# A four-block Flamingo-style layer: the low-rank stage takes its tables, its deviations and its neighbour's first tiles at other places

**Profile.** The page is one execution under the profiler, slowest core; times in us unless marked ns, Lnnn a source line. Parts: engine busy times, 40 slices in busy tenths (PEclk is TensorE's granted clock), DMA queues, the critical chain, the costliest instruction groups (busy, mean ns, idle before and its releaser), DMA issues. The chain is left out here.

```text
span 1398.1 us, 18502 instructions
## 1 busy us (share of the span) xinstructions
PE 1282.5 (92%) x5900; PEld 650.7 (47%) x5901; DVE 800.9 (57%) x1763; ACT 426.1 (30%) x1175; POOL 287.4 (21%) x178
## 2 busy tenths in 40 slices
PE   5588999989878999999999999999999889899999
PEld 1122222222255455544555455554555445677753
DVE  6887778998667045751457315582256767222227
ACT  6301422111023233432333324332243240344430
POOL 2545666656000000000000000000000000466630
PEclk9779999999979999999999999999999999999999
DMA  6000000000080010000100001000000084554547
GB/s 225 1 1 1 16 16 1 1 1 1 1 312 24 0 31 1 1 0 0 30 0 0 0 0 30 0 0 1 0 1 1 1 334 149 187 170 168 165 158 293
DMA packets 42803, 81.20 MB, mean 58 GB/s; under 512 B 20336, under 2 KB 20976, under 8 KB 42224
## 3 DMA queue, kind: packets, MB, share of 16 engines
q1 hardware_dynamic: 34768, 55.19, 11.2%
q0 software_dynamic: 7680, 25.17, 5.4%
q10 hardware_dynamic: 288, 0.00, 0.0%
HBM read 59.38 MB, written 20.97 MB: 57 GB/s over the span
## 5 line engine op out<-in xcount | busy, mean ns | idle before, releaser
L1012 PE MATMUL big_ps<-wo_sb,ot 128*128 128x512 f32 x384 | 176.5, 595 | 5.0 <-DVE ot L1133 5.0
L1264 POOL DMA_INDIRECT xg<-xn_rows,tok_of x4 | 4.1, 1013 | 840.3 <-DVE tok_of L1506 839.4
L948 ACT ACTIVATE probs<-s_ps,npeak 128x128 f32<-128x128 f32 x256 | 91.6, 362 | 270.1 <-PE p_ps L1053 233.3
L1003 PE MATMUL big_ps<-ht,wq_sb 128*128 128x512 f32 x384 | 171.4, 592 | 0.0
L582 DVE TENSOR_TENSOR prod<-ring_ps,v_c 128x1024 f32<-128x1024 f32 x128 | 151.8, 1215 | 28.5 <-PE ring_ps L442 28.0
L246 POOL TENSOR_TENSOR prod<-q_p,k_c 128x2048 f32<-128x2048 f32 (+1 forms) x32 | 118.0, 3722 | 66.9 <-ACT q_p L304 66.9
L442 PE MATMUL ring_ps<-attn,sel 32*128 32x512 f32 x512 | 100.9, 662 | 32.8 <-DVE prod L582 20.9
L401 PE MATMUL out_ps<-prod,w 64*64 64x512 f32 x1024 | 130.0, 626 | 0.0
L1003 PEld LDWEIGHTS big_ps<-ht,wq_sb 128*128 128x128 f32 x384 | 70.1, 190 | 73.9 <-issue 72.8
L1012 PEld LDWEIGHTS big_ps<-wo_sb,ot 128*128 128x128 f32 x384 | 67.9, 190 | 70.6 <-issue 66.4
L1087 DVE COPY v<-big_ps 128x384 f32<-128x384 f32 x32 | 17.8, 557 | 142.1 <-PE big_ps L995 142.1
(11 more groups left out here) (236 smaller groups left out, 1790.1 us busy)
## 6 DMA issues: line engine op xcount, KB each, us to landing
wr<-in_w_routed SPq DMA_DIRECT2D x4, 3072.0 KB, 14.9
wr<-y_rows SPq DMA_DIRECT2D x32, 256.0 KB, 6.3
X<-in_x SPq DMA_DIRECT2D x4, 1024.0 KB, 9.8
ht<-in_ctx_t SPq DMA_DIRECT2D x16, 256.0 KB, 4.5
out<-X SPq DMA_DIRECT2D x16, 256.0 KB, 7.1
wq_sb<-in_wq SPq DMA_DIRECT2D x1, 3072.0 KB, 14.1
wo_sb<-in_wo SPq DMA_DIRECT2D x1, 3072.0 KB, 21.1
xn_rows<-xg SPq DMA_DIRECT2D x12, 256.0 KB, 3.0
```

Of the source, the lines that this page charges most:

```text
L948: nc.scalar.activation(probs[:, u % 3, g2, :], s_ps[u % 2][:, g2 * P:(g2 + 1) * P], ACT.Exp, bias=npeak[:, u % 3, g2:g2 + 1], accum_out=to ...
L1003: last = nc.tensor.matmul(ps[:, :], wq_sb[:, c, (a * HC + k) * P:(a * HC + k + 1) * P], ht[:, c, :, 1, :], start=(c == 0), stop=(c == CH - 1))
L1012: last = nc.tensor.matmul(ps[:, :], ot[:, a % 2, c, k * P:(k + 1) * P], wo_sb[:, a * HC + c, :], start=(c == 0), stop=(c == HC - 1))
```

**Old kernel.**

| | us |
|---|---|
| median of 3 runs (lowest, highest) | 1397.07 (1394.95, 1399.08) |
| the profiled execution, its own time | 1399.88 |
| span of that execution, first to last instruction | 1398.1 |
| `window_attention`, to PE's last matmul | 0 to 380.6 |
| from there to the first key projection of `latent_attention` | 380.6 to 448.8 |
| `latent_attention` from there | 448.8 to about 1119.7 |

**Reference program.**

```python
x = x + tanh(g_xattn[0]) * windowed_attention(layernorm(x), ctx)
x = x + tanh(g_ffn[0])   * low_rank_expert(layernorm(x))
x = x + tanh(g_xattn[1]) * latent_attention(layernorm(x), ctx)
x = x + tanh(g_ffn[1])   * routed_experts(layernorm(x))

def low_rank_expert(x):                          # the stage of this change
    logits = einsum('bsd,ed->bse', x, route_w)   # 8 experts
    topk_v, topk_idx = top_k(logits, 1)
    weight = one_hot(topk_idx, 8) * topk_v
    h = einsum('bsd,erd->bser', x, A)            # 8 experts x rank 16
    return einsum('bser,eor->bso', weight[..., None] * h, Bw)
```

**Patch.** Five edits, the last of them only of storage:

1. The three table loads of the low-rank stage are issued by SP at the start of `window_attention`, behind the loads of `x`, into one tile `early_late` that lives to the end of the kernel (the last two blocks reuse its columns for `gt`, `best1`, `best2` and `silu_sb`).
2. The reciprocal deviations and the shift (`minus_mean`) of tiles 0 to 7 for the low-rank stage are made in `window_attention`: DVE adds epsilon at `v == 7`, ACT takes the root after its last exponential, DVE inverts at `v == 8`.
3. The statistics of tiles 8 to 15 move from the end of `window_attention` into DVE's rounds 0 to 3 of `top1_lora`; the aggregation, variance and deviation of these tiles follow in rounds 3 to 5.
4. The normalisation of a tile in `top1_lora` goes from DVE (`tensor_scalar`) to ACT (an Identity activation with `rstd` as scale and `minus_mean` as bias).
5. The normalisation, transposes and copies of octet 0's four tiles move into `top1_lora` as rounds 16 to 19 of its pipeline; DVE makes their deviations in rounds 9 and 11. `latent_attention` still runs `deviations` at its start, for the other octets.

The diff, cut to its core:

```diff
 # window_attention
+            for dst, src in lora:                       # sync, behind the loads of x
+                sp.dma_start(dst, src).then_inc(lora_in, 16)
...
+            root(2)                                     # scalar, behind the last exponential
...
+                    if v == 7 and m == 1:
+                        variances(2)
+                    if v == 8 and m == 2:
+                        inverse_deviations(2)
...
             add_out(UNITS - 1)
-            for t in range(PAIRS, TILES):
-                next_stats(t)
-            next_means(1)
 # top1_lora, scalar
+            normal(0)
+            normal(1)
+            for n in range(ROWS_IN):                    # 20 rounds: 16 tiles and octet 0's four
+                act.wait_ge(turned, n + 1)
                 if n < TILES:
-                    act.wait_ge(turned, n + 1)
...
                     nc.scalar.copy(xt[:, n % 2], t_ps[n % 2][:, :]).then_inc(xt_ready, 1)
+                else:
+                    k = n - TILES
+                    nc.scalar.copy(ht[:, :, 2 * k:2 * k + 2, 1, :],
+                                   t_ps[n % 2][:, :].rearrange(...)).then_inc(xt_ready, 1)
+                if n + 2 < ROWS_IN:
+                    normal(n + 2)
+                if n == 4:
+                    root(1, LATE)
+                if n == 10:
+                    root(2, NEXT)
-                if n >= 2:
+                if 2 <= n <= TILES + 1:
...                                                      # wht copy as before
 # top1_lora, tensor
-            for n in range(TILES + 3):
+            for n in range(ROWS_IN):
-                if n < TILES:
-                    pe.wait_ge(xn_ready, n + 1)
...
+                pe.wait_ge(xn_ready, n + 1)             # transposes in all 20 rounds
...
 # top1_lora, vector
-            deviations(nc, dve, own, mv, rstd, var_ready, std_ready)
-            dve.wait_ge(w_in, 48)
-            normalise(nc, xn[:, 0, :], X, 0, mv, rstd).then_inc(xn_ready, 1)
+            dve.wait_ge(lora_in, 48)
...
-                    own.mark(nc.vector.tensor_reduce(best[:], logits, AX_X, ALU.max))
-                if n + 1 < TILES:
-                    normalise(nc, xn[:, (n + 1) % 2, :], X, n + 1, mv, rstd).then_inc(xn_ready, 1)
+                    own.done(V.tensor_reduce(best[:], logits, AX_X, ALU.max))
...
+                if n == 0:
+                    late_stats(range(8, 12))
+                if n == 1:
+                    late_stats(range(12, 14))
+                if n == 2:
+                    late_stats(range(14, 16))
+                if n == 3:
+                    own.wait()
+                    for t in range(PAIRS, TILES):
+                        own.mark(V.bn_aggr(mv[:, t, :], bn[:, t, :]))
...
+                if n == 3:
+                    variances(LATE)
+                if n == 5:
+                    inverse_deviations(1, LATE)
+                if n == 9:
+                    variances(NEXT)
+                if n == 11:
+                    inverse_deviations(2, NEXT)
 # latent_attention
-            for k in range(OT_TILES):                   # vector
-                normalise(nc, xn[:, k % 2, :], X, k, mv, rstd).then_inc(xn_ready, 1)
-            for k in range(OT_TILES):                   # tensor
-                pe.wait_ge(xn_ready, k + 1)
-                turn(k, big_ps[k % 2])
-            for k in range(OT_TILES):                   # scalar
-                take_latents(k, big_ps[k % 2], big_free[k % 2])
```

More of the change, by code:

```diff
@@ L38 @@
 LORA_E, RANK = 8, 16
+LORA_W = LORA_E + LORA_E * RANK
 QH, KV, HD1 = 16, 4, 96
@@ L738, in _, with normal, root @@
         def _(act):
-            act.wait_ge(var_ready, 1)
-            nc.scalar.activation(rstd[:, :], rstd[:, :], ACT.Sqrt).then_inc(std_ready, 1)
-            for n in range(TILES + 2):
+            def normal(r):
+                t = r % TILES
+                if r == PAIRS:
+                    act.wait_ge(shift_ready, 1)
+                if r == TILES:
+                    act.wait_ge(shift_ready, 2)
+                    act.wait_ge(added, OT_TILES)
+                nc.scalar.activation(xn[:, r % 2, :], X[:, t, :], ACT.Identity, bias=minus_mean[:, t:t + 1],
+                                     scale=rstd[:, t:t + 1]).then_inc(xn_ready, 1)
+            def root(k, tiles):
+                act.wait_ge(var_ready, k)
+                nc.scalar.activation(rstd[:, tiles], rstd[:, tiles], ACT.Sqrt).then_inc(std_ready, 1)
+            normal(0)
+            normal(1)
+            for n in range(ROWS_IN):
+                act.wait_ge(turned, n + 1)
                 if n < TILES:
-                    act.wait_ge(turned, n + 1)
                     if n >= 2:
@@ L755, in _ @@
         def _(pe):
-            pe.wait_ge(w_in, 48)
-            for n in range(TILES + 3):
+            pe.wait_ge(lora_in, 48)
+            for n in range(ROWS_IN):
                 s = n % 2
-                if n < TILES:
-                    pe.wait_ge(xn_ready, n + 1)
[L761 to L765, removed]
+                pe.wait_ge(xn_ready, n + 1)
+                if n >= 2:
+                    pe.wait_ge(xt_ready, n - 1)
+                for c in range(CH):
+                    last = nc.tensor.transpose(t_ps[s][:, c * P:(c + 1) * P], xn[:, s, c * P:(c + 1) * P], ident[:, :])
+                last.then_inc(turned, 1)
                 if 1 <= n <= TILES:
@@ L807, in _ @@
                 if routing:
                     own.wait()
-                    own.mark(nc.vector.scalar_tensor_tensor(among[:], logits, best[:, 0:1], desc[:],
-                                                            ALU.is_equal, ALU.mult))
+                    own.mark(V.tensor_reduce(first[:], among[:], AX_X, ALU.max))
                 if n >= 4:
-                    dve.wait_ge(added, n - 3)
-                    nc.vector.bn_stats(bn[:, n - 4, :], X[:, n - 4, :]).then_inc(stats_done, 1)
+                    dve.wait_ge(stats_done, n - 3)
@@ L814, in _ @@
+                    own.mark(V.bn_aggr(mv[:, n - 4, :], bn[:, n - 4, :]))
                 if routing:
                     own.wait()
-                    own.mark(nc.vector.tensor_reduce(first[:], among[:], AX_X, ALU.max))
-                if n >= 4:
-                    dve.wait_ge(stats_done, n - 3)
-                    nc.vector.bn_aggr(mv[:, n - 4, :], bn[:, n - 4, :])
-                if routing:
-                    own.wait()
-                    own.mark(nc.vector.tensor_scalar(weight[:], among[:], first[:, 0:1], best[:, 0:1],
-                                                     ALU.is_equal, ALU.mult))
+                    own.mark(V.tensor_scalar(weight[:], among[:], first[:, 0:1], best[:, 0:1], ALU.is_equal, ALU.mult))
@@ L1185, in route @@
         gates = sb("gates", [P, T, 32])
-        scores, work, among, best1, best2, pos = (
-            sb(n, [P, T, E]) for n in ("scores", "work", "among3", "best1", "best2", "pos"))
+        scores, work, among, pos = (sb(n, [P, T, E]) for n in ("scores", "work", "among3", "pos"))
+        best1, best2 = (picks[:, k * T * E:(k + 1) * T * E].rearrange("p (t e) -> p t e", t=T) for k in range(2))
         top, gtop, gwork, gamong, keep = (sb("top3", [P, T]), sb("gtop", [P, T, EGROUPS]), sb("gwork", [P, T, EGROUPS]),
```

108 lines of the change are left out of this document (60 added, 48 removed).

**After the run.** Change in run time: -1.0%.

| | before | after |
|---|---|---|
| median of 4 runs (lowest, highest), us | 1396.52 (1394.95, 1399.08) | 1384.62 (1373.51, 1386.89) |
| ratio, 95% interval | | 0.9896 [0.9868, 0.9923] |
| the profiled execution, and its span | 1399.88, 1398.1 | 1386.44, 1384.6 |

The kernel is 11.9 us faster by its medians, 13.5 by the two profiled executions; 16.6 were forecast. The four times of after spread over 13 us, those of before over 4. The executions of after that were run later (eight more) lie between the same ends, and over all twelve the median is 1383.0. Before, too, spread further later: 1390.96 to 1400.13 over all its 28 executions.

A forecast was written before the change was run, and what follows sets the result against it. Bound: a 68 us stretch before latent attention where PE works 48 at mean clock 0.83, unfilled by other engines. 9.66 - 0.2 + 0.95 + 1.0 + 0 + 4.7 + 0.5 = 16.6 off 1397.07 gives 1380.5 us, range 1374.5 to 1388.

The forecast's parts named there:

- The sign: Whole kernel: faster, chance 0.95; slower 0.03, no difference 0.02.
- front: Window stage's end to the first low-rank transpose: 9.66 us gained; the window stage itself pays 0.2.
- back: Last statistics to first key projection: 5.00 us shrink to a loop entry of 0.3, 4.7 gained.
- First rounds: First transpose to round 4's best logit: 2.95 us gained at full clock, 2.0 lost to half clock, 0.95 net.
- rival (a): The clock holds in the first rounds: 18.6 us gained, 1378.5; chance 0.27.
- Steady rounds: Twelve low-rank rounds: PE's list sets 2.50 us each, the 2.75 rounds vanish; 30.0 against 31.09, 1.0 gained.
- Rival (b): ACT or waits between engines pace the low-rank rounds at 2.75 us: 12.1 to 13.6 gained, about 1384; chance 0.11.
- Tail: Round 16's best logit to the last statistics: 0 us change, bounds 0 and 0.9 lost.
- Key projections: First key projections in the latent block run at full clock after PE's shorter stand: 0.5 us gained.
- rival (c): Clock falls at back too, or stays down 9 us at front: 11.9 to 14.0 us gained, about 1384; chance 0.14.
- Beyond the change: First value projection to the kernel's end: 0 us in the forecast.

The follow-up runs named there:

- again: The changed kernel itself, unaltered, timed in further runs: median of six 1380.70 us, 0.988 of before.
- wh_early: Changed kernel with DVE's weighted product ahead of the add and the next routing step not waiting for the aggregation: median 1377.68 us, 0.9864 of before.
- no2: Changed kernel with deviations and shift of tiles 0 to 7 made at the low-rank stage's start again: 74.95 us from the gap on, against 73.73.
- no4: Changed kernel with tiles 0 to 15 normalised on DVE again, ACT keeping only octet 0's four: one run, 1383.48 us.
- look2: The changed kernel, unaltered, run once more for a further trace: 1382.42 us.
- warm_early: Changed kernel with matmuls whose results nobody reads added at the window stage's start: median 1379.07 us, 0.986 of before.

**Why the prediction came out as it did.**

The sign, the range and the two large terms (front and back) were right; the median of four came out 4.1 us above the forecast. Part of that is luck either way: the median of the six runs of `again`, 1380.70, would have met it. Step by step, by the table of gains:

**Front: right.** 2.75 against the 2.65 of the walk. The window stage paid 0.13, within its bounds, but traces of one kernel differ there by 3.5, so that no trace shows the price of the three instructions. Undone one at a time, each of the three edits gives its wait back.

**First rounds: the walk was right, the clock was chance.** The best logit of round 4 was put 9.75 after the first transpose at full clock; 10.03 were measured at full clock. The forecast took 2.0 off for half speed. Of four traces of the changed kernel two show the fall, at 1.0 and 1.6 us; the profiled one doesn't, so rival (a) held for its front.

**Steady rounds: the step that failed** is "PE sets the round and the 2.75s go", with PE's list read as 2.50. The bare list is 2.34 (`wh_early`), and the 2.50 and 2.75 of the earlier trace rows were already one loop of two rounds, 5.25. In after it is 5.08. The working also read DVE's round without the normalisation as 2.19, from the end of the pipeline; in the steady rounds it is 2.38 from best logit to best logit where DVE has no wait (408.70 to 411.08), in part because `weight` now waits for the aggregation, a wait that the sum left out. Hence 0.61 instead of 1.0, although edit 4 alone is worth 2.52. Rival (b) fell: the rounds don't go to 2.75, and the 0.24 that PE waits with ACT's `xn` as its end (409.09) stands in the other round as well, with no such wait (411.78).

**Tail: right** to 0.15.

**Back: right, its size a little off.** The term was the way into the loop, 0.3 taken, 0.76 measured, inside the bounds of 0.1 and 0.9. So the first key projection comes 1.08 after the last statistics, where within 0.7 was to show it.

**Key projections: wrong.** The step was that after a shorter stand of PE they would run at full clock, 0.5 gained. They ran some 3 us at half (434 to 436 at 0.50 above) and 1.17 were lost. That is half of rival (c), whose lower bound is a slip: twice 2.6 off 16.6 leaves 11.4, not 11.9. All four traces of after have 22.4 here; 20.7, at full clock, stands in `no2` and `no4`, with the same code at the handover. So the clock was not to be taken as certain on either side; why it holds in these two stays open.

**Beyond the change: not reckoned.** The sum ended with the key projections. 2.11 us went in the last block, where the same code met the clock's changes at other moments; `look2` gets them back.

By the terms the size that failed is then the clock: at the front it was 2.0 better than forecast, and behind it 1.7 and 2.1 worse. That these partly cancel is luck. What remains open is what the executions of 1372 to 1375 us do otherwise; none was traced.

**What to carry to other kernels.**

Read a steady round as a loop: go from one engine's hand-over to the next engine's and back, add the parts, and divide by the rounds that the loop spans. Shortening an engine's list helps only by what lies on that way, and reordering it (the product before the add, and no wait for the aggregation) was worth nearly as much over twelve rounds as taking an instruction away, 2.06 against 2.52. An edit that takes work off an engine can add a wait to the same list; compare what waits for what, before and after. Where PE stands for some microseconds, reckon each following stretch at both clocks, further down the kernel as well, and don't judge an edit worth 2 us by one execution: compare the stages in the trace.

**What the runs showed of the hardware.**

- Stretches of the same code go with the granted clock: the key projections took 20.70 or 22.40, the first rounds 10.02 or 11.65, 64 matmuls of 48 columns 7.90 (clock 0.90) or 10.53 (0.67). Whole executions of the one kernel differ by 13 us, as much as the change is worth, and their mean granted clock goes with their time (0.984 at a span of 1371.7, 0.974 at 1385.1).
- Longer work on PE isn't longer time: in `warm_early` PE was busy 54.35 of 64 us instead of 43.31 at the window's start, and the stage ended 1.6 to 5.1 us earlier than in the four traces of after.
- DVE starts 0.32 and 0.34 after its last instruction at a block's start. PE, which raises two semaphores and sets up a loop first, ran its first key projection 0.76 after DVE's start (431.25 to 432.01).
